# Three-part bf16 products, block-diagonal bias products and filling matmuls around the token-choice layer

## The chip, the core and the metric

The kernel runs on one core of a Trainium2 chip. A core has TensorE (PE, with its weight loads as PEld), VectorE (DVE), ScalarE (ACT), GpSimd (POOL) and a queue for transfers (SP). The metric is the device time of one execution in microseconds. "Before" is the kernel as it stands, "the change" the diff shown below.

## The reference, cut to what matters

Four pairs of layers work on x of shape (4, 512, 128), each pair a cross-attention over a context of 4 x 77 rows and then a mixture of experts, with x added back each time: `x = x + xattn_l(norm(x), ctx); x = x + ffn_l(norm(x))`. Three of these places matter here.

- **Layer 0's experts (token choice).** A gate gives each of 2048 tokens its two best of 8 experts; the weights are rescaled across the 4 batches at a position; then, per batch and expert, only the 256 highest of 512 tokens keep their weight (a selection with an exact threshold). The output is gelu(x W1 + b1) masked by the kept choices, times W2, plus the kept choices times b2.
- **Layer 1's attention (masked).** 16 heads of 8 numbers, biases on queries, keys and values, and an additive mask of 512 x 77.
- **Layer 2's attention.** The same shape without biases or mask.

Keys are folded beforehand: for each head G = Wk Wq (128 x 128), then M = G ctx (128 x 308), so that scores are M times x. To keep float32's precision at bf16's speed the kernel splits an operand into a high and a low bf16 part and adds three products: high x high, high x low, low x high.

## The kernel before, in words

Each engine has its own program, and semaphores order them. The order of the layers is a0 f0 a1 f1 a2 f2 a3 f3 (attention, experts). The stage around the change is f0, with the preparation of a1's keys inside it. In order:

**TensorE** (`pe_f0`): eight groups of three 128 x 512 bf16 products into the gelu; four transposes of the rescaled gates (bank 4, semaphore `r0["rt"]`); then `pe_prep(pe, 1)`; then, after `r0["sel"]` (the selection) and `m1["bqf"]`, `spread` (the selection spread over partitions into banks 0 to 3) and `down` (times W2, into banks 4 and 5), four batches each; after batch 1's `down` the transposes of a1's first norm (`pe_norm`). Then a1 begins with five filling matmuls (L308) and its twelve row-maximum steps (L714 and on).

`pe_prep(pe, 1)` holds: 32 bias products with one output column each (L366, float32, 8 partitions deep); four groups of four products G (L375, float32); 16 heads' products M, three bf16 matmuls of 308 columns each (L388 to L390), where head h waits until GpSimd has made the low part of head h - 2 (`R["ml"]`); 40 value products in float32 (L403: ten segments `SEGS` of 128 context rows per batch, 16 or 24 columns out); two float32 products for the bias row (L411, L412).

**ScalarE** (`act_prep`): copies each G and each M out twice, rounded and in float32 (L546 to L564), then the values (L571).

**GpSimd** (`pool_prep1`): splits the mask into three parts after its transfer (L623 to L637); makes G's and M's low parts (L641, L645); then, once both value copies are there, bias, mask and split of the values (L653 to L660), a few small operations on the bias row (L666 to L671) and four long products into `selq` (L674), which raise `m1["chain"]` to 7, on which a1 waits; then a1's first norm (`pool_norm`).

**VectorE** (`dve_f0`): rescales the gates, copies their transposes out of bank 4 (`RT`, L1720), finds 32 thresholds bit by bit in 31 rounds of four dependent instructions (L1727, L1729, L1731, L1733), then ties (L1736 to L1742) and raises `r0["sel"]`. After that it multiplies the gelu with the spread selection (`hidden_kept`, L1750), adds `down`'s result to x (`residual`, L1755), and runs a1's first norm in between.

**SP**: g1, ctxP (the context three times side by side), the mask and the selectors are loaded when a0 is done (L342 to L348); the weights `fw` come in 12 pieces during a0 and VectorE splits each into `fh` and `fl` (`dve_weights`, L1476 and L1478); `pw` holds float32 weights.

In f1's last batch TensorE's steps 20 to 23 of a2's preparation (`pe_prep_step`, L447) make a2's values by the same float32 products, ten per batch.

## Time and profile before

| | us |
|---|---|
| median of three runs | 1390.79 (1387.93 to 1393.49) |
| the profiled execution, its own time | 1394.15 |
| its span in the trace | 1392.4 |
| TensorE's mean granted clock | 0.894 of full |

The profile is of one execution; times in its rows are from the start of the span. [...]

### The profile page before, as it was taken

The numbers are of one execution on the slowest core, as the hardware profiler recorded it, in microseconds if no ns is written. First come the engines' busy times: TensorE is split into PE (matmuls) and PEld (weight loads), VectorE is DVE, ScalarE is ACT, GpSimd is POOL, SyncE is SP. The second block draws the span as 40 slices with busy tenths as digits, with TensorE's granted clock in tenths as the row PEclk, the third lists the DMA queues.
The fourth block names the chain that finished last, engine by engine and source line by source line (L and its number), as shares of the span: only waits on it lengthen the run. The fifth ranks groups of instructions, "written<-read, shape, count | busy, mean of one in ns | idle before, by whom it ended". The sixth has DMA issues, their size and how long they took to land.

```text
span 1392.4 us, 25240 instructions
## 1 busy us (share of the span) xinstructions
PE 1138.7 (82%) x9597; PEld 740.5 (53%) x9714; DVE 860.3 (62%) x2249; ACT 711.7 (51%) x1438; POOL 638.8 (46%) x642
## 2 busy tenths in 40 slices
PE   4478979989987799988799977668887969888766
PEld 2235555655655475544566744335554536656666
DVE  3666666777447823454577755447788765564498
ACT  2246756757763401444454424446866745555355
POOL 1235565656763451445322225433545554554356
PEclk9689999999995557999899989869999979999888
DMA  5000000000000100000000000000000000000000
GB/s 181 0 1 14 26 13 14 14 26 14 26 11 22 39 0 0 2 1 1 14 1 1 1 0 1 1 17 15 1 1 1 1 1 1 1 2 1 1 9 25
DMA packets 6180, 17.60 MB, mean 13 GB/s; under 512 B 1836, under 2 KB 2434, under 8 KB 5724
## 3 DMA queue, kind: packets, MB, share of 16 engines
q1 hardware_dynamic: 6060, 15.98, 3.8%
q8 instruction: 78, 1.28, 0.4%
q14 instruction: 42, 0.34, 0.1%
HBM read 14.85 MB, written 1.05 MB: 11 GB/s over the span
## 4 chain that ended last, share of the span: by engine, by line
PE 58%; DVE 21%; POOL 10%; ACT 5%; issue 5%; SPq 1%; DMA 0%; POOLq 0%; another core or an unknown queue 0%; DVEq 0%; ACTq 0%
POOL P L1006 4%; DVE xn L266 3%; PE ps L970 3%; DVE mx L728 3%; PE ps L1801 3%; PE ps L1958 2%; PE ps L1948 2%; PE ps L1949 2%; DVE mx L1164 2%; PE ps L1947 2%; PE ps L1227 2%; PE ps L1155 2%; POOL rstd L282 2%; PE ps L1229 2%; PE ps L1228 2%
## 5 line engine op out<-in xcount | busy, mean ns | idle before, releaser
L1006 POOL TENSOR_TENSOR P<-P 128x512 bf16<-128x512 f32 (+1 forms) x304 | 351.9, 1173 | 326.5 <-ACT P L991 325.3
L988 ACT ACTIVATE P<-ps 128x512 bf16<-128x512 f32 (+1 forms) x272 | 161.9, 595 | 95.3 <-PE ps L1229 32.1
L991 ACT ACTIVATE P<-ps 128x512 f32<-128x512 f32 (+1 forms) x272 | 161.8, 595 | 31.5 <-POOL P L1006 31.5
L1164 DVE TENSOR_REDUCE mx<-ps 128x1 f32<-128x589 f32 x128 | 97.1, 767 | 78.7 <-PE ps L1158 76.9
L728 DVE TENSOR_REDUCE mx<-ps 128x6 f32<-128x462 f32 x144 | 79.9, 581 | 75.1 <-PE ps L714 38.3
L266 DVE TENSOR_SCALAR xn<-x,mv,rstd 128x128 f32<-128x128 f32 x128 | 70.4, 611 | 28.9 <-POOL rstd L282 28.8
L2157 POOL TENSOR_SCALAR work<-work 128x512 f32<-128x512 f32 x36 | 35.0, 971 | 96.1 <-DVE work L2115 96.1
L1155 PE MATMUL ps<-work,xh 128*128 128x512 bf16 x123 | 50.1, 411 | 20.9 <-DVE mx L1164 10.6
L2195 PE MATMUL ps<-fh,xh 128*128 128x128 bf16 x256 | 50.2, 235 | 15.8 <-DVE x L2324 12.8
L2038 ACT ACTIVATE work<-ps,cols 128x512 f32<-128x512 f32 x72 | 47.4, 688 | 21.2 <-PE ps L1949 20.7
L825 PE MATMUL ps<-V,P 128*128 128x27 bf16 (+2 forms) x320 | 32.5, 175 | 30.4 <-POOL P L1006 30.2
L1948 PE MATMUL ps<-xl,fh 128*128 128x512 bf16 x140 | 55.3, 395 | 0.9 <-issue 0.4
L1949 PE MATMUL ps<-xh,fl 128*128 128x512 bf16 x142 | 55.6, 391 | 0.2
L1801 PE MATMUL ps<-pw,work 128*128 128x128 f32 x384 | 51.0, 277 | 5.1 <-DVE work L1897 5.1
L1856 ACT ACTIVATE work<-ps 128x512 f32<-128x512 f32 x48 | 28.3, 597 | 52.2 <-PE ps L1794 50.9
L1801 PEld LDWEIGHTS ps<-pw,work 128*128 128x128 f32 x384 | 48.1, 191 | 9.9 <-DVE work L1897 6.1
L714 PE MATMUL ps<-Mh,xh 128*128 128x462 bf16 x144 | 46.7, 359 | 7.8 <-DVE mx L728 7.2
L1947 PE MATMUL ps<-xh,fh 128*128 128x512 bf16 x133 | 52.2, 393 | 0.1
L1246 PE MATMUL ps<-V,P 128*128 128x65 bf16 (+1 forms) x384 | 45.5, 195 | 7.7 <-POOL P L1006 7.7
L317 ACT ACTIVATE xt<-ps 128x512 f32<-128x512 f32 x24 | 14.4, 600 | 71.8 <-PE ps L299 71.8
L286 POOL TENSOR_TENSOR xl<-xt,xh 128x512 bf16<-128x512 f32 x32 | 37.2, 1164 | 28.5 <-ACT xh L319 28.5
L825 PEld LDWEIGHTS ps<-V,P 128*128 128x128 bf16 (+1 forms) x320 | 27.1, 97 | 43.4 <-POOL P L1006 37.8
(426 smaller groups left out, 3781.7 us busy)
## 6 DMA issues: line engine op xcount, KB each, us to landing
work<-in_fw SPq DMA_DIRECT2D x12, 418.0 KB, 3.2
pw<-in_pw SPq DMA_DIRECT2D x1, 3264.0 KB, 12.4
attn<-in_selB SPq DMA_DIRECT2D x4, 308.0 KB, 3.7
x<-in_x SPq DMA_DIRECT2D x1, 1024.0 KB, 4.8
attn<-in_g SPq DMA_DIRECT2D x1, 1024.0 KB
out_x<-x SPq DMA_DIRECT2D x4, 256.0 KB, 2.1
attn<-in_g SPq DMA_DIRECT2D x1, 512.0 KB
V<-in_ctxP SPq DMA_DIRECT2D x1, 462.0 KB, 4.9
```

Of the source, the lines that this page charges most:

```text
L266: last = nc.vector.tensor_scalar(xn[:, j, :], src[:, j, :], mv[:, j, 0:1], rstd[:, j:j + 1], ALU.subtract, ALU.mult)
L728: nc.vector.tensor_reduce(mx[:, q, h0:h0 + n], bank(j % 2, n * KC).rearrange("p (h k) -> p h k", h=n), AX, ALU.max).then_inc(s["mx"], 1)
L825: nc.tensor.matmul(o, ph, vh, start=t == 0 and q % 2 == 0, stop=False, skip_group_check=True)
L988: nc.scalar.activation(Ph[n % 3][0:rows, :], src, ACT.Exp, **kw)
L991: nc.scalar.activation(Pf[n % 2][0:rows, :], src, ACT.Exp, **kw).then_inc(s["ex"], 1)
L1006: nc.gpsimd.tensor_tensor(Pl[n % 3][0:rows, :], Pf[n % 2][0:rows, :], Ph[n % 3][0:rows, :], ALU.subtract).then_inc(s["pl"], 1)
L1155: nc.tensor.matmul(bank(pair), xq, MX[:, h % 2, :], start=True, stop=True)
L1164: nc.vector.tensor_reduce(mx[:, q, h:h + 1], ps[:, p:p + 512 + KC], AX, ALU.max).then_inc(L[0]["mx"], 1)
L1801: last = nc.tensor.matmul(bank(5 + u % 2, 128, off=128 * q), hb[8 + u % 2][:, 128 * q:128 * q + 128], wdown(u), start=True, stop=True)
L1947: nc.tensor.matmul(o, wh, xh[:, b, :], start=True, stop=False)
L1948: nc.tensor.matmul(o, wh, xl[:, b, :], start=False, stop=False)
L1949: nc.tensor.matmul(o, wl, xh[:, b, :], start=False, stop=True).then_inc(s["h"], 1)
```

## The change

- **Bias products**: 32 products with one column become two with 16: the weights are Wq and Wk whole (128 x 128), the moving operand a block-diagonal matrix of the biases (`wqb`, a new transfer of 128 x 288).
- **Values of a1 and a2** (`pe_values3`): each float32 product becomes three bf16 ones. The context's parts come from `ch` and `cl` by six SBUF-to-SBUF transfers of pieces of 154 bytes (3,072 pieces) in place of one load; the weights' parts come as `fw("x", ...)`, by which each of the 12 pieces of weights grows from 836 to 878 columns.
- **`down` of f0**: the kept hidden values are split (`kept_h` by ScalarE, `kept_l` by VectorE), and W2 and b2 too; 12 float32 matmuls per batch become 32 bf16 ones. `spread(b + 2)` moves ahead of `down(b)`, a1's first `pe_norm` from after batch 1 to after batch 2, and VectorE's order is rewritten.
- **Filling matmuls** (bank 4 in place of 3): four after each head in a1's key preparation (64), 24 after the preparation; the five at the head of a1 are gone. The first of them waits until VectorE has copied bank 4.
- b2's parts are made by GpSimd early in a0; `in_mask`'s two loads count on `in_c`, so VectorE and ScalarE start after eleven small loads.

```diff
-FW = {"f0": 8 + 256, "f1": 8 + 1024 + 2048, "f2": 8 + 9 * 512, "f3": 16 + 2048}
+FW = {"f0": 8 + 256, "f1": 8 + 1024 + 2048, "f2": 8 + 9 * 512, "f3": 16 + 2048, "x": 2 * 128 + 256}
...
-        ctxP = V[:, 900:900 + B * 3 * KC]
+        ctxP3 = [V[:, o:o + B * 3 * KC // 2].bitcast(BF16) for o in (900, 1362)]
...
-                sp.dma_start(ctxP, A["ctxP"]).then_inc(m1["cp"], 16)
+                sp.dma_start(wqb, A["wqk"]).then_inc(R["gld"], 16)
+                sp.wait_ge(c0["xh"], 1)
+                sp.wait_ge(c0["xl"], 2)
+                for part, src in zip(ctxP3, (ch, cl)):
+                    for r in range(3):
+                        sp.dma_start(part.rearrange("p (b r k) -> p b r k", b=B, r=3)[:, :, r, :],
+                                     src[:].rearrange("p (b k) -> p b k", b=B)).then_inc(m1["cp"], 16)
...
+        GLD = [16, 48, 64, 80]
+        wqb = V[:, 3756:4044]
+        wqk, bdiag = wqb[:, 0:256], wqb[:, 256:288]
+
+        def pe_values3(o, l, b, seg):
+
+            w, off, h0, h1, at = seg
+            ph, pl = [part[:, 3 * KC * b + off:3 * KC * b + off + 128] for part in ctxP3]
+            vh, vl_ = [fw("x", 128 * (l - 1) + 8 * h0, 8 * (h1 - h0), part) for part in (fh, fl)]
+            nc.tensor.matmul(o, ph, vh, start=True, stop=False)
+            nc.tensor.matmul(o, ph, vl_, start=False, stop=False)
+            return nc.tensor.matmul(o, pl, vh, start=False, stop=True)
+
         def pe_prep(pe, l):
             kh, kl = keys_parts(l)
-            pe.wait_ge(R["gld"], 16 * (l + 1))
+            pe.wait_ge(R["gld"], GLD[l])
             J = DIM[l]
             if l == 1:
 
                 for i in range(2):
-                    for h in range(16):
-                        last = nc.tensor.matmul(bank(7, 1, off=16 * i + h), gw[0:8, 1 - i, h, :], bkq[:, i, h:h + 1],
-                                                start=True, stop=True)
+                    last = nc.tensor.matmul(bank(7, 16, off=16 * i), wqk[:, 128 * i:128 * i + 128], bdiag[:, 16 * i:16 * i + 16],
+                                            start=True, stop=True)
                 last.then_inc(m1["up"], 1)
             for g in range(NH[l] // 4):
                 if g >= 2:
@@ -388,21 +406,23 @@
                 nc.tensor.matmul(o, Gh[:, h, :], kh[:], start=True, stop=False)
                 nc.tensor.matmul(o, Gh[:, h, :], kl[:], start=False, stop=False)
                 nc.tensor.matmul(o, Gl[:, h, :], kh[:], start=False, stop=True).then_inc(R["mp"], 1)
+                if l == 1:
+                    if h == 0:
+                        pe.wait_ge(r0["ch"], 14)
+                    pe_keep_clock(pe, 4)
...
+                pe.wait_ge(m1["cp"], 16 * 7)
+                pe.wait_ge(fsp["lo"], B * STAGES_PER_BATCH + 1)
                 for b in range(B):
-                    for w, off, h0, h1, at in SEGS:
-                        last = nc.tensor.matmul(bank(5 + b // 2, 8 * (h1 - h0), off=8 * NSEG * (b % 2) + 8 * at),
-                                                ctxP[:, 3 * KC * b + off:3 * KC * b + off + 128], wv[:, 8 * h0:8 * h1],
-                                                start=True, stop=True)
+                    for seg in SEGS:
+                        last = pe_values3(bank(5 + b // 2, 8 * (seg[3] - seg[2]), off=8 * NSEG * (b % 2) + 8 * seg[4]), 1, b, seg)
...
-                    last = nc.tensor.matmul(bank(4, 8 * (h1 - h0), off=8 * at), ctxP[:, 3 * KC * b + off:3 * KC * b + off + 128],
-                                            pwv("wv2")[:, 8 * h0:8 * h1], start=True, stop=True)
+                    last = pe_values3(bank(4, 8 * (h1 - h0), off=8 * at), 2, b, (w, off, h0, h1, at))
...
+            pool.wait_ge(in_c, 16 * 11)
+            nc.gpsimd.tensor_copy(b2s[:, 0], b2raw).then_inc(const, 1)
+            pool.wait_ge(const, 7)
+            nc.gpsimd.tensor_tensor(b2s[:, 1], b2raw, b2s[:, 0], ALU.subtract).then_inc(const, 1)
...
+            pe_keep_clock(pe, 24)
...
             def down(b):
-                pe.wait_ge(r0d["hs"], 2 * b + 2)
+                pe.wait_ge(r0d["kl"], b + 1)
                 if b >= 2:
                     pe.wait_ge(done, s["first"] + b - 1)
                 for q in range(QT):
                     o = bank(4 + b % 2, 128, off=128 * q)
                     for g in range(2):
-                        nc.tensor.matmul(o, hs0[b % 2][:, g, 128 * q:128 * q + 128], pwv("w2_0")[:, 128 * g:128 * g + 128],
-                                         start=g == 0, stop=False)
-                    last = nc.tensor.matmul(o, self_[:, 128 * q:128 * q + 128], b2s[:, b, :], start=False, stop=True)
+                        kh, kl_ = [part[b][:, g, 128 * q:128 * q + 128] for part in (kept_h, kept_l)]
+                        wh, wl = [fw("x", 256 + 128 * g, 128, part) for part in (fh, fl)]
+                        nc.tensor.matmul(o, kh, wh, start=g == 0, stop=False)
+                        nc.tensor.matmul(o, kh, wl, start=False, stop=False)
+                        nc.tensor.matmul(o, kl_, wh, start=False, stop=False)
+                    nc.tensor.matmul(o, selb[:, 128 * q:128 * q + 128], b2s[:, 0, b, :], start=False, stop=False)
+                    last = nc.tensor.matmul(o, selb[:, 128 * q:128 * q + 128], b2s[:, 1, b, :], start=False, stop=True)
                 last.then_inc(r0d["o"], 1)
 
             spread(0)
             spread(1)
             for b in range(B):
+                if b + 2 < B:
+                    spread(b + 2)
                 down(b)
-                if b < B - 2:
-                    spread(b + 2)
-                if b == 1:
+                if b == 2:
...
+            for b in range(B):
+                act.wait_ge(r0d["hs"], 2 * b + 2)
+                nc.scalar.activation(kept_h[b], hs0[b % 2], ACT.Copy).then_inc(r0d["kh"], 1)
...
-                        dve.wait_ge(r0d["o"], b - 1)
+                        dve.wait_ge(r0d["kl"], b - 1)
                     nc.vector.tensor_tensor(hs0[b % 2][:, g, :], G0[:, b, g, :], bank(2 * (b % 2) + g), ALU.mult).then_inc(r0d["hs"], 1)
+
+            def hidden_low(b):
+                dve.wait_ge(r0d["kh"], b + 1)
+                nc.vector.tensor_tensor(kept_l[b], hs0[b % 2], kept_h[b], ALU.subtract).then_inc(r0d["kl"], 1)
...
             hidden_kept(0)
             hidden_kept(1)
+            hidden_low(0)
+            hidden_kept(2)
+            hidden_low(1)
             residual(0)
             dve_stats(dve, norm_of(2, 0))
-            hidden_kept(2)
+            hidden_kept(3)
+            hidden_low(2)
+            residual(1)
             dve_scale(dve, norm_of(2, 0))
-            residual(1)
-            hidden_kept(3)
+            hidden_low(3)
...
-                    if i == 1:
-                        pe_keep_clock(pe, 6)
...
+    bd = np.zeros((16, 8, 2, 16), f)
+    for h in range(16):
+        bd[h, :, 0, h], bd[h, :, 1, h] = bk[h], bq[h]
+    t["wqk"] = np.concatenate([I["L1_xattn_Wq"], I["L1_xattn_Wk"], bd.reshape(128, 32)], 1)
```

## Rows read from the trace of the kernel before

**Rows 1.** The chain of waits, 412 to 552 us: start, length, engine, output and line.

```profile
434.41 13.24 PE ps L366 x64
...
478.62 16.89 PE ps L403 x80
...
510.65 4.48 POOL attn L674 x2
...
533.85 2.34 PE ps L308 x5
```

**Rows 2.** Windows of the stage: length, busy PE, PEld, DVE, ACT, POOL, granted clock, DMA.

```profile
455.70:478.40 22.70, 13.72 (x49) 5.00 (x49) 20.47 (x81) 13.81 (x32) 12.42 (x16) 0.50 0.19 60
...
498.60:533.80 35.20, 34.42 (x108) 24.39 (x110) 9.43 (x25) 1.23 (x2) 18.18 (x17) 0.50 0.00 0
```

**Rows 3.** VectorE's timeline, 435 to 500 us: start, length, what, idle before.

```profile
435.28 0.15 DVE L1727 TENSOR_TENSOR th<-th,bits 32x1 int32<-32x1 int32 x1
...
453.15 0.48 DVE L1733 TENSOR_TENSOR th<-th 32x1 f32<-32x1 f32 x1
...
479.65 0.73 DVE L1736 TENSOR_SCALAR_CACHE_REDUCE aT<-work,th 32x512 f32<-32x512 f32 x1
...
483.84 0.41 DVE L1742 CAST P<-aT 32x512 bf16<-32x512 f32 x1
499.28 2.48 DVE L1750 TENSOR_TENSOR work<-work,ps 128x512 f32<-128x512 f32 x4 [15.03 <-PE ps L1635]
```

**Rows 4.** GpSimd's timeline, 452 to 516 us.

```profile
452.47 1.15 POOL L641 TENSOR_TENSOR Gl<-P,Gh 128x512 bf16<-128x512 f32 x1 [0.55 <-ACT P L550]
...
496.12 1.02 POOL L653 TENSOR_TENSOR aT<-aT,bvx 128x400 f32<-128x400 f32 x1 [15.71 <-ACT P L571]
...
506.22 8.91 POOL L674 TENSOR_TENSOR attn<-cxf,delta 32x1232 bf16<-32x1232 f32 x4
```

**Rows 5.** Windows where the granted clock rises and falls.

```profile
427.00:428.00 1.00, 1.00 (x3) 0.31 (x3) 0.93 (x3) 0.40 (x1) 0.85 (x3) 0.50 0.00 0
428.00:429.00 1.00, 0.93 (x4) 0.20 (x2) 0.96 (x2) 0.68 (x2) 1.00 (x1) 0.96 0.00 0
434.40:435.40 1.00, 1.00 (x9) 1.00 (x8) 0.86 (x3) 0.00 (x0) 0.00 (x0) 0.76 0.00 0
```

**Rows 6.** TensorE's timeline: small bf16 matmuls of a1's values at full clock.

```profile
554.65 0.17 PE L826 MATMUL ps<-V,P 128*128 128x18 bf16 x1
...
554.68 0.17 PE L827 MATMUL ps<-V,P 128*128 128x18 bf16 x1
```

**Rows 7.** The low parts of the weights, by line: shortest, median, longest.

```profile
L1478 DVE TENSOR_TENSOR fl<-work,fh x12: 1028/1030/1870, 114.1 to 390.1; 128x836 bf16<-128x836 f32 x12
```

**Rows 8.** TensorE's timeline: 128-column bf16 matmuls of f3 at half clock.

```profile
1352.07 0.31 PE L2196 MATMUL ps<-fl,xh 128*128 128x128 bf16 x1
1352.18 0.31 PE L2197 MATMUL ps<-fh,xl 128*128 128x128 bf16 x1
```

**Rows 9.** A window four microseconds on in the same run of matmuls.

```profile
1357.00:1358.00 1.00, 1.00 (x28) 1.00 (x26) 1.00 (x6) 0.98 (x4) 1.00 (x1) 1.00 0.00 0
```

**Rows 10.** ScalarE's timeline, 519 us.

```profile
519.50 0.63 ACT L319 ACTIVATE xh<-xt 128x512 bf16<-128x512 f32 x1
```

**Rows 11.** The chain of waits in f1, from 765 us.

```profile
788.60 2.14 PE ps L447 x20
```

**Rows 12.** Window of f1's last batch, the four value steps in it.

```profile
773.00:812.00 39.00, 37.03 (x270) 29.08 (x275) 25.06 (x82) 14.04 (x26) 9.38 (x16) 1.00 0.01 2
```

**Rows 13.** Transfers, 7 to 9 us: packets, and their share of 16 engines.

```profile
DMA packets 764, 0.19 MB, mean 97 GB/s; under 512 B 604, under 2 KB 730, under 8 KB 764
...
q1 hardware_dynamic: 764, 0.19, 47.5%
```

**Rows 14.** GpSimd's timeline in a0: idle before.

```profile
88.50 1.15 POOL L1006 TENSOR_TENSOR P<-P 128x512 bf16<-128x512 f32 x1 [15.46 <-ACT P L991]
```

**Rows 15.** The chain of waits, 0 to 60 us.

```profile
10.05 5.43 DMA attn<-in_g
```

More of the change, by code:

```diff
@@ L52 @@
 _at = 0
-for _n, _w in (("wv0", 512), ("wv1", 128), ("wv2", 128), ("wv3", 1024), ("wo0", 512), ("wo1", 128), ("wo2", 128), ("wo3", 1024),
-               ("w2_0", 256), ("sw3", 512), ("w3", 1024), ("w2_2", 1152)):
+for _n, _w in (("wv0", 512), ("wv3", 1024), ("wo0", 512), ("wo1", 128), ("wo2", 128), ("wo3", 1024),
+               ("sw3", 512), ("w3", 1024), ("w2_2", 1152)):
     PW[_n] = (_at, _w)
@@ L307, in pe_keep_clock @@
             for _ in range(n):
-                nc.tensor.matmul(bank(3), ones[:, 0:128], ones[:], start=True, stop=True)
+                nc.tensor.matmul(bank(4), ones[:, 0:128], ones[:], start=True, stop=True)
         def act_norm(act, m):
@@ L1531, in fw @@
         def fw(f, off, n, part=fh):
-            return part[:, FOFF[f"f{f}"] + off:FOFF[f"f{f}"] + off + n]
+            at = FOFF[f if f == "x" else f"f{f}"] + off
+            return part[:, at:at + n]
         def pe_router(pe, f, b):
@@ L1594, in build @@
         junk = work[0:32, 4608:5120]
+        kept_h, kept_l = [[work[:, 1024 * b + 512 * i:1024 * b + 512 * i + 512].bitcast(BF16).rearrange("p (g s) -> p g s", g=2)
+                           for b in range(B)] for i in range(2)]
         hs0 = [work[:, o:o + 1024].rearrange("p (g s) -> p g s", g=2) for o in (5120, 4096)]
@@ L1719, in dve_f0 @@
             dve.wait_ge(r0["rt"], 1)
+            dve.wait_ge(const, 8)
             lk(nc.vector.tensor_copy(RT, bank(4, S, 32)))
+            assert k[0] == 14, k[0]
             lk(nc.vector.memset(th[:], 0.0))
             thi = th[:, :].bitcast(I32)
-            dve.wait_ge(in_c, 16 * 9)
+            dve.wait_ge(in_c, 16 * 11)
             for i in range(BITS):
@@ L2374, in _ @@
                 sp.wait_ge(done, F[3]["first"] + b + 1)
-                sp.dma_start(out[:, b], x[:, b]).then_inc(out_s, 16)
-            sp.wait_ge(out_s, 16 * B)
+                sp.dma_start(out[:, b], x[:, b]).then_inc(x_dma, 16)
+            sp.wait_ge(x_dma, 16 * (B + 1))
         @block.gpsimd
```

39 lines of the change are left out of this document (18 added, 21 removed).

## Prediction

> **What bounds the kernel now.** I read the chain of waits first, because a stage is worth only what it holds of the path to the end; then the windows of that stretch for the clock; then each engine's timeline in it, to see who is ready before it is asked.
>
> The chain [rows 1] passes between 434 and 536 us through TensorE nearly without a break: 13.24 us of one-column bias products, the key preparation, 16.89 us of float32 values, GpSimd's long products, the float32 `down` and the five filling matmuls, which end at 536.19. [...] And VectorE has its selection ready at 483.84 + 0.41 = 484.25, but idles 15.03 us until 499.28, because `spread` stands behind the whole preparation on TensorE's queue [rows 3]. GpSimd begins with the values at 496.12 and ends `selq` at 515.13, 19.0 us later [rows 4]. So TensorE's float32 work holds back two chains; once it shrinks, VectorE's selection is what ends last.
>
> **The bias products** go from 64 passes in 13.24 us to 4 passes of the shape of the value products, 16.89 / 80 = 0.21 us each [rows 1]: 0.84 us. Everything in the preparation starts 12.4 us earlier; the key products, at 455.7 before [rows 2], start at about 443.3.
>
> **The key stage with its fillers.** Before, 22.70 us for eight pairs of heads [rows 2], 2.84 us a pair, with TensorE busy for 13.72 us in it: it waits for the loop TensorE, ScalarE, GpSimd. A filler costs 2.34 / 5 = 0.47 us at half clock [rows 1], so a pair gets 8 x 0.47 = 3.74 us on top of its own 1.6 (busy time less the overlap of its ends), 5.3 us, all on TensorE's queue. At full clock that is 2.65 us, about the loop's own length, which loses some 0.3 us by the faster products. When does the clock rise? In f0's first products it is 0.50 up to 428 and 0.96 in the microsecond after, some four microseconds into a dense row of 512-column bf16 matmuls that starts at 423.99 [rows 5]. The fillers make the queue as dense. I take one pair at 5.3 and seven at 2.6: 23.5 us, ending at 466.8. If the clock never rose, eight pairs would cost 42.4 us.
>
> **The values**: 80 float32 passes become 120 bf16 ones. Small bf16 matmuls at full clock start 0.03 us apart [rows 6]; at 0.025 to 0.03 that is 3.0 to 3.6 us, at half clock about 6. They end at 470.0, 25 us earlier than before. The two bias-row products (2.8 us at half clock, 495.3 to 498.1, so 1.4) and the 24 fillers (24 x 0.23 = 5.6) follow, until 477, when TensorE idles until the selection. These 24 are hidden by that idle time; without it they would cost their 5.6 us, at half clock 11.
>
> **GpSimd** can start at 470.6 after ScalarE's copy, and its 19.0 us [rows 4] end at 489.6. That is earlier than a1's first norm needs it (at about 501 below). But it now runs beside VectorE's 31 rounds, 479.65 - 435.28 = 44.4 us, 1.43 each [rows 3]. Row 453.15 shows the price: L1733, of 0.15 us as a rule, took 0.48 and ended at 453.63, while GpSimd's L641 ran from 452.47 to 453.62 [rows 3, 4]. The same in the weights' low parts, 1.03 us alone and 1.87 at worst [rows 7]: a VectorE instruction with two inputs in SBUF waits for the end of GpSimd's. From 470.6 on about six rounds are left. Beside operations of about 0.9 us a round is stretched to 1.9, some +0.5 each; beside `selq`'s products of 2.2 us to 2.2. That makes +3 for the rounds, and for the ties after them (4.6 us, two or more instructions that can be held for up to 2.2 us each) +3 more. I take the selection at 490 instead of 484.25; both ends are 484.5 (no collision) and 493 (every instruction loses its turn).
>
> [...]
>
> **After the selection** (S). Before, from the first `spread` at about 498.6 to 536.19, 37.6 us. Now per batch: `hidden_kept` 2 x 0.62 [rows 3]; `hidden_low` on 1024 columns, from 1.03 on 836 [rows 7], 1.25; `residual` 0.7; once the norm's statistics 1.3 and scale 1.1, as between 508.95 and 517.66 before. VectorE thus has 4 x 3.2 + 2.4 = 15.2 us to do. `down` is 32 matmuls that start 0.11 us apart at half clock [rows 8], 3.4 us, half of it at full. In f3 such a run starts at half clock and is at 1.00 after some five microseconds [rows 9], so I let batch 0 run at half and the others at full. Laid out in order: first `hidden_kept` S + 1.0 to 2.3, the second to 3.5, low 0 to 4.9, kept 2 to 6.2, low 1 to 7.4; `down` 0 from 5.0 to 8.4; residual 0 to 9.3, statistics 10.6, kept 3 11.9, low 2 13.1, residual 1 13.8, scale 14.9, low 3 16.1; `down` 3 from 16.3 to 18.2, when a1's first maximum step may start. ScalarE's `kept_h` (1.1 us for 1024 columns, from 0.63 for 512 [rows 10]) lies beside the second `hidden_kept`. So a1 starts at 490 + 18.6 = 508.6 instead of 536.2: **-27.6 us**. All at half clock it would be 22 us after S, all at full 17.
>
> [...]
>
> **a2's values in f1**: 2.14 us on the chain [rows 11], four times; 30 bf16 matmuls at 0.03 are 0.8. **-5.4 us**, if nothing else in those units is due at once; VectorE has room in them, 25.06 of 39 us busy in the batch [rows 12].
>
> **What costs.** The pieces of weights grow by 5%, 12 x (0.05 + 0.03) = 1.0 us of VectorE in a0; I take +0.5. The 3,072 small pieces: 764 packets took 0.475 x 16 x 2 us = 15.2 us of engine time, 0.020 each [rows 13], so 3,072 x 0.020 / 16 = 3.8 us ahead of the mask, less the 4.9 us of the load they replace: nothing. b2's split (two operations, under 2 us) lies in GpSimd's 15.46 us of idle time before a0's first parts [rows 14]. Two more loads ahead of VectorE's start (0.8 us) lie beside g0's load, on which TensorE waits until 15.48 [rows 15]. The five fillers at the head of a1 are in the 27.6.
>
> **Sum**: -27.6 - 5.4 + 0.5 = -32.5. The profiled execution took 1394.15 us (1.75 around its span): 1361.7. It lies 3.4 above the median of the runs, 1390.79: 1358.3.
>
> **Rivals.** (1) *The clock stays low*: the fillers, in 308-column company and with waits between, do not raise it. For it: 35 us of busy float32 did not [rows 2]. Against it: these are 512-column bf16 as at 428 [rows 5]. Then the keys end at 443.3 + 42.4 = 485.7, values 6 later, bias rows 2.8, fillers 11: 505.5, where `spread` can start; 22 us later, 527.5, a1 starts, its first steps slow too (+3). Gain 6 + 5: about 1380. Chance 0.12. (2) *No collision*: S = 484.5 and `down` at full clock: a1 at 502, -34 - 5.4: 1351. Chance 0.15. (3) *The collision is worse*, S at 495, or f1 gives nothing: 1363 to 1368. Chance 0.13. (4) *The small pieces are slow, and the kernel gets slower.* The mask is queued behind them, and GpSimd does its 6 us of splitting before the first low part of G, needed at 438. If a piece costs t, the mask lands at about 419 + 3,072 t / 16. At 0.27 us a piece it lands at 471, everything after is 38 us late, and the gain is gone; above that the kernel is slower, at 0.35 by 15 us: 1406. For it: packets of over 2 KB take 0.1 to 0.2 us. Against it: the small ones took 0.020 [rows 13]. Chance 0.03. (5) *The change doesn't do what it says* on the path, as TensorE is not what ends last: then only f1's 5 us and some of the preparation count, 1383. VectorE's 15.03 us of idle time speak against it [rows 3]. Chance 0.03. The forecast, 1352 to 1364, keeps 0.54.
>
> About 0.5%, 7 us, is what a measurement of this kernel can tell from no change. All but (4) and part of (5) are beyond it: faster 0.94, same 0.03, slower 0.03. The range must reach (2) and (3), and part of (1): 1347 to 1373.
>
> **What would show it.** After: L366 four passes in about 0.8 us; the granted clock 1.00 in most of the key stage and 0.50 when `spread` starts; TensorE idle for 8 us or more before `spread`; rounds of 1.9 and 2.2 us in VectorE's last six; the selection at 487 to 493; a1's first maximum step 27 us earlier; L447 under 1 us. It would be wrong if the clock stayed at 0.50 in the key stage, or if GpSimd's chain, not VectorE's, released a1's first norm.

## The result, and where the time went

The changed kernel takes 1374.63 us (median of 4 runs, 1373.54 to 1377.08) against 1392.14 for the kernel before, measured along with it: ratio 0.9877, 95% interval 0.9856 to 0.9898. Faster by 17.5 us, where 32.5 were forecast and the range ended at 1373. The two profiled executions differ by 19.7 us (1374.43 against 1394.15), and the steps below are made up between these two.

Each row of the table is the start of the same VectorE or TensorE instruction in the two timelines; the selection's row is the end of its last instruction. The forecast charged 0.5 us to a0 in its sum alone, so the last column has it only from f1's last batch on.

| mark | before | after | ahead by | forecast |
|---|---|---|---|---|
| copy of RT, behind a0 | 434.44 | 431.19 | 3.3 | 0 |
| selection ends | 484.25 | 490.85 | -6.6 | -5.75 |
| TensorE's first maximum step of a1 | 535.99 | 514.28 | 21.7 | 27.6 |
| a1, norm statistics of a later batch | 612.63 | 592.95 | 19.7 | 27.6 |
| f1's last batch | 830.42 | 806.19 | 24.2 | 32.5 |
| f2's last batch | 1115.55 | 1092.48 | 23.1 | 32.5 |
| a3, norm statistics of a later batch | 1179.92 | 1160.12 | 19.8 | 32.5 |

TensorE's preparation does what was forecast, and a little better. Its timeline after the change (start, length, line, operands, count, idle time before and what ended it):

```profile
431.00 0.57 PE L384 MATMUL ps<-V 128*128 128x16 f32 x4
...
439.07 0.44 PE L406 MATMUL ps<-ch,Gh 128*128 128x308 bf16 x1
...
460.84 0.17 PE L373 MATMUL ps<-fh,V 128*128 128x16 bf16 x1
460.87 0.17 PE L374 MATMUL ps<-fl,V 128*128 128x16 bf16 x1
...
463.86 0.77 PE L431 MATMUL ps<-ctxT,P 128*128 128x308 f32 x2
...
465.27 5.35 PE L308 MATMUL ps<-ones 128*128 128x512 bf16 x24
490.92 2.31 PE L1662 MATMUL ps<-P,expd 32*128 32x512 bf16 x5 [20.30 <-DVE P L1778]
```

A float32 product has two rows in these views: 4 for the two bias products here, 64 for the 32 of before and 80 for the 40 values [rows 1]. A row lasts longer than the distance to the next start: 0.17 us at 460.84 and 460.87. The bias products take 0.57 us in place of 13.24 [rows 1]; the keys 21.8 us; the values 3.0 in place of 16.89. Then TensorE is idle for 20.30 us and is released by VectorE's `P`, the end of the selection. So VectorE sets the start of `spread`, as forecast. What it does meanwhile is the first of the two surprises (VectorE: instructions of two of the 31 rounds and the end, then the first and the last of the residual sums behind `down`):

```profile
475.04 1.96 DVE L1769 TENSOR_TENSOR th<-th 32x1 f32<-32x1 f32 x1
477.03 2.17 DVE L1763 TENSOR_TENSOR th<-th,bits 32x1 int32<-32x1 int32 x1
479.24 0.73 DVE L1765 TENSOR_SCALAR_CACHE_REDUCE work<-work,th 32x512 f32<-32x512 f32 x1
...
480.25 1.16 DVE L1769 TENSOR_TENSOR th<-th 32x1 f32<-32x1 f32 x1
481.45 2.19 DVE L1763 TENSOR_TENSOR th<-th,bits 32x1 int32<-32x1 int32 x1
...
490.44 0.41 DVE L1778 CAST P<-aT 32x512 bf16<-32x512 f32 x1
...
499.72 0.69 DVE L1795 TENSOR_TENSOR x<-ps,x 128x512 f32<-128x512 f32 x1 [1.93 <-PE ps L1677]
...
514.38 0.69 DVE L1795 TENSOR_TENSOR x<-ps,x 128x512 f32<-128x512 f32 x1 [4.53 <-PE ps L1677]
```

GpSimd at that time runs `selq`:

```profile
474.73 8.91 POOL L693 TENSOR_TENSOR attn<-cxf,delta 32x1232 bf16<-32x1232 f32 x4
```

In the two rounds that lie beside it, two instructions of 0.15 us each are held, each until one of `selq`'s four products ends: 6.9 us for the four. Fourteen others, held beside GpSimd's low parts and its operations on the values, lose 4.5 us. All 62 of them exceed 0.15 us by 11.4 us together; the 31 of L1733 and 31 of L1727 did by 1.6 before. The difference is the whole of the 59.7 us from RT to the selection's end, against 49.8.

The second surprise is `down`. The windows of the stage (length, busy PE, PEld, DVE, ACT, POOL, granted clock as a share of full speed, DMA):

```profile
440.00:460.00 20.00, 20.00 (x107) 9.99 (x105) 18.18 (x66) 14.16 (x31) 11.76 (x16) 0.94 0.21 68
475.00:485.00 10.00, 0.00 (x0) 0.00 (x0) 9.65 (x13) 0.00 (x0) 8.63 (x4) 0.50 0.00 0
...
500.00:505.00 5.00, 5.00 (x37) 2.97 (x36) 4.09 (x14) 1.06 (x1) 1.23 (x2) 0.50 0.00 0
505.00:510.00 5.00, 5.00 (x37) 3.37 (x35) 3.40 (x7) 0.00 (x0) 0.00 (x0) 0.50 0.00 0
...
520.00:525.00 5.00, 4.82 (x26) 2.05 (x26) 3.51 (x6) 0.00 (x0) 0.00 (x0) 1.00 0.01 3
```

The fillers do raise the clock in the keys (0.94 over 20 us; 0.50 before, [rows 2]; and 0.50 without fillers, in e3 below). In `down` it stays at 0.50 through all four batches, although TensorE is busy nearly without a break from 495.3 to 514.3. And a quarter of a batch has this shape:

```profile
495.32 0.29 PE L1673 MATMUL ps<-fh,work 128*128 128x128 bf16 x1 [1.66 <-DVE work L1790]
...
495.82 0.31 PE L1675 MATMUL ps<-fh,work 128*128 128x128 bf16 x1
496.07 0.28 PE L1676 MATMUL ps<-b2s,P 32*128 32x128 bf16 x1
496.15 0.31 PE L1677 MATMUL ps<-b2s,P 32*128 32x128 bf16 x1
496.39 0.29 PE L1673 MATMUL ps<-fh,work 128*128 128x128 bf16 x1
...
514.28 0.56 PE L733 MATMUL ps<-Mh,xh 128*128 128x462 bf16 x1
```

From one quarter's first matmul to the next is 1.07 us (495.32 to 496.39), where eight at the 0.107 between equals (495.50 to 495.82 for three) would be 0.86: the starts before and behind the pair with 32 rows are 0.25 and 0.24 apart. From the selection's end to a1's first maximum step at 514.28 it is 23.4 us; 18.6 were forecast.

### The profile page after: what moved, and what is told of

It reads as the page before. It is cut to its first block, busy times and chain, and to the rows that moved or that the text cites. A ratio compares the mean times of both kernels' runs of the same rounds, so it can differ in the third digit from the quotient of the medians.

```text
span 1372.6 us, 25642 instructions
## 1 busy us (share of the span) xinstructions
PE 1116.9 (81%) x9848; PEld 703.9 (51%) x9848; DVE 874.4 (64%) x2253; ACT 717.6 (52%) x1442; POOL 641.2 (47%) x644
## 3 DMA queue, kind: packets, MB, share of 16 engines
HBM read 14.52 MB, written 1.05 MB: 11 GB/s over the span
## 4 chain that ended last, share of the span: by engine, by line
PE 56%; DVE 26%; POOL 8%; ACT 4%; issue 4%; SPq 1%; DMA 0%; POOLq 0%; DVEq 0%; ACTq 0%
POOL P L1025 4%; DVE xn L266 3%; PE ps L989 3%; DVE mx L747 3%; PE ps L1845 3%; PE ps L2002 3%; PE ps L1991 2%; PE ps L1992 2%; DVE mx L1183 2%; PE ps L1993 2%; DVE work L1765 2%; PE ps L1174 2%; PE ps L1245 2%; POOL rstd L282 2%; PE ps L1248 2%
## 5 line engine op out<-in xcount | busy, mean ns | idle before, releaser
L2082 ACT ACTIVATE work<-ps,cols 128x512 f32<-128x512 f32 x72 | 47.4, 688 | 21.1 <-PE ps L1993 20.6
L844 PE MATMUL ps<-V,P 128*128 128x27 bf16 (+2 forms) x320 | 32.5, 175 | 30.4 <-POOL P L1025 30.2
L1991 PE MATMUL ps<-xh,fh 128*128 128x512 bf16 x144 | 56.9, 395 | 0.0
L280 POOL TENSOR_TENSOR veps<-mv,epst 128x4 f32<-128x4 f32 x40 | 8.0, 201 | 102.1 <-DVE mv L256 102.1
L1845 PEld LDWEIGHTS ps<-pw,work 128*128 128x128 f32 x384 | 48.1, 191 | 9.8 <-DVE work L1941 6.1
L1245 PE MATMUL ps<-xh,work 128*128 128x512 bf16 x128 | 49.2, 384 | 2.5 <-ACT P L1010 1.8
```

What stands on the lines that cost most here:

```text
L1245: nc.tensor.matmul(o, mh, xh[:, b, :], start=True, stop=False)
L1845: last = nc.tensor.matmul(bank(5 + u % 2, 128, off=128 * q), hb[8 + u % 2][:, 128 * q:128 * q + 128], wdown(u), start=True, stop=True)
L1991: nc.tensor.matmul(o, wh, xh[:, b, :], start=True, stop=False)
```

## The experiments

Each run also has a run of the kernel before on its chip; ratios are to that. Columns: the stretch from the copy of RT to the selection's end, then from there to TensorE's first maximum step of a1.

| kernel | median us | ratio (95%) | RT to end | end to a1 |
|---|---|---|---|---|
| changed | 1374.63 | 0.9877 (0.9856 to 0.9898) | 59.7 | 23.4 |
| e1_fill | 1372.72 | 0.9869 (0.9843 to 0.9896) | 59.7 | 23.2 |
| e2_noport | 1370.92 | 0.9843 (0.9814 to 0.9872) | 55.5 | 23.4 |
| e3_nofill | 1375.30 | 0.9885 (0.9861 to 0.9910) | 59.1 | 23.4 |
| e4_both | 1368.61 | 0.9849 (0.9819 to 0.9878) | 56.6 | 22.8 |
| e5_nob2 | 1366.8, one run | | 59.7 | 17.0 |
| e6_bias | 1382.92 | 0.9922 (0.9892 to 0.9952) | 53.3 | 37.1 |
| e7_selq | 1360.48 | 0.9775 (0.9756 to 0.9795) | 49.6 | 22.0 |
| e8_awake | 1360.59 | 0.9769 (0.9748 to 0.9791) | 49.7 | 20.6 |
| e9_b2first | 1355.45 | 0.9751 (0.9731 to 0.9771) | 49.6 | 18.8 |
| e10_b2fill | 1355.90 | 0.9754 (0.9736 to 0.9772) | 49.6 | 15.6 |
| e11_a1fill | 1354.90 | 0.9745 (0.9726 to 0.9765) | 49.6 | 15.6 |
| e12_swap | 1356.67 | 0.9758 (0.9741 to 0.9775) | 49.7 | 17.6 |

**e1_fill: more fillers up to the selection.**

```
-            pe_keep_clock(pe, 24)
+            pe_keep_clock(pe, 109)
```

> The changed kernel with 109 filling matmuls behind the key preparation in place of 24, so that TensorE stays busy over the 20.3 us in which it otherwise waits for the selection. Theory A (the clock that fell in that wait is the reason why the path after the selection took 23.4 us and not 18.6): the granted clock is 1.00 from the first spread on, the selection still ends at about 490.9, a1's first maximum step starts 5 to 6 us earlier and a1's first scores lose nothing, so 6 to 8 us less than the changed kernel's 1374.6: about 1367. Rival B (that stretch is VectorE's own work and transfers of control): clock up, time the same within 2 us. Rival C: the 109 run past the selection and cost as much as they give.

Its windows behind the selection (end at 488.92):

```profile
485.00:490.00 5.00, 3.01 (x13) 1.02 (x12) 4.24 (x9) 0.00 (x0) 0.00 (x0) 1.00 0.00 0
490.00:495.00 5.00, 2.62 (x18) 1.43 (x17) 4.90 (x8) 2.58 (x3) 0.00 (x0) 0.68 0.00 0
495.00:500.00 5.00, 5.00 (x35) 2.92 (x34) 2.99 (x12) 0.59 (x1) 0.20 (x1) 0.50 0.00 0
```

TensorE has two idle pieces of some 1.95 us, one in front of `spread` and one in front of `down`. The clock is still 1.00 through the first, and falls in the second (0.89 from 491 to 492, then 0.50). `down` has 0.50 again and the stretch is 23.2 us. Fillers that end before the hand-over buy nothing; the time is within the intervals of the changed kernel's.

**e2_noport: rounds whose instructions read one tensor of SBUF.**

```
-  tensor_tensor(thi[:, 1:2], thi[:, 0:1], bits[:, i:i + 1], ALU.bitwise_or)
+  tensor_scalar(thi[:, 1:2], thi[:, 0:1], 1 << (BITS - 1 - i), None, ALU.bitwise_or)
-  tensor_tensor(th[:, 0:1], th[:, 0:1], th[:, 3:4], ALU.max)
+  tensor_scalar(th[:, 0:1], th[:, 3:4], th[:, 0:1], None, ALU.max)
```

> The changed kernel with the two VectorE instructions of each selection round that read two SBUF tensors (or, max) written with one SBUF tensor and a scalar (an immediate, a [32,1] operand). Theory A (they wait for GpSimd's instruction to end, which made 31 rounds 54.2 us long instead of about 42.6): no round is stretched, all take 1.38 to 1.40 us, the selection ends 10 us earlier at about 481, and the kernel gains 8 to 10 us: about 1365. [...] Rival C: the selection ends earlier but GpSimd's selq, which ends at 483.6, or the low parts made during it hold the path: gain under 4 us.

Every round now takes 1.42 us, with GpSimd beside it or not. But the ties that follow meet `selq`. VectorE, then GpSimd, in this kernel:

```profile
479.38 2.52 DVE L1774 TENSOR_SCALAR work<-work,th 32x512 f32<-32x512 f32 x1
481.94 3.15 DVE L1775 TENSOR_TENSOR_SCAN work<-ones,work 32x512 f32<-32x512 bf16 x1
485.12 2.58 DVE L1776 SCALAR_TENSOR_TENSOR work<-work,th 32x512 f32<-32x512 f32 x1
```

```profile
477.15 10.00 POOL L693 TENSOR_TENSOR attn<-cxf,delta 32x1232 bf16<-32x1232 f32 x4
```

They take 0.47, 1.21 and 0.74 us undisturbed (in the changed kernel, from 487.20 on, behind `selq`). Of 10 us saved in the rounds 5.8 are lost in the ties: the collision moved rather than went. The first of the three has one input in SBUF. It took 2.52 us beside a product of `selq`, where the one-input instructions of 32x1 in the rounds were not held once: 0.20 us at most in all 31. What sets the two apart no run here shows.

**e3_nofill: none of the 88 fillers.**

```
-                    pe_keep_clock(pe, 4)
-            pe_keep_clock(pe, 24)
```

> The changed kernel without any of its 88 filling matmuls. Theory A (they buy nothing on the path: the key stage is not what ends last, and the clock they raise is lost again before the selection): the key stage runs at half clock for 22.7 us, the values about 6 us, GpSimd starts its value products some 4 us later; the selection moves by less than 3 us either way, the rest is as it was: 1371 to 1378. Rival B (the fillers carry part of the gain): 1380 or more.

1375.30, the changed kernel's time. The granted clock is 0.50 in its keys (440 to 460 us), and its values come later, but the selection ends last either way. All 88 fillers are worth nothing here, because what they speed up is not on the path.

**e4_both: the rounds of e2 and 70 fillers.** The edits are those of e1 and e2, with 70 in place of 109.

> The changed kernel with both edits: rounds that read one SBUF tensor, and 70 filling matmuls behind the preparation, which end at about 480.5, when the selection ends too. If both theories hold: selection at 481, clock 1.00 from there, a1 starts 15 us earlier than in the changed kernel: about 1358 to 1361. If only the rounds gain: 1366. If the clock alone: 1368.

56.6 us and 22.8: e2's gain, with the ties still held, and no more from the fillers than in e1.

**e5_nob2: `down` without b2.** This kernel leaves out the two products of b2, and so its share of the result.

```
-  nc.tensor.matmul(o, selb[:, 128 * q:128 * q + 128], b2s[:, 0, b, :], start=False, stop=False)
-  last = nc.tensor.matmul(o, selb[:, 128 * q:128 * q + 128], b2s[:, 1, b, :], start=False, stop=True)
```

> The changed kernel without the two 32-row products of b2 in down (b2's share is left out). Theory A, the 32-row pair is what makes down dear and keeps the clock low: in the changed kernel each quarter of down took 1.075 us, of which six 128-row matmuls are 0.64 and the pair 0.43; without it a batch takes 2.6 us in place of 4.3, the granted clock is 1.00 soon after the first batch, and from the end of the selection to the first maximum step of a1 it is about 18 us in place of 23.4. Rival B, the clock falls in the idle time before down and returns only with wider products: the batches take 2.6 us at half clock, the clock is still 0.50 up to a1's scores, and the stretch is about 20 us. Rival C, VectorE's own work sets the stretch: it stays within 1 us of 23.4.

17.0 us in place of 23.4, with the clock at its lower level up to 506.1, twelve matmuls before the end of `down` (window of this kernel):

```profile
495.00:500.00 5.00, 5.00 (x42) 3.97 (x40) 4.61 (x15) 1.06 (x1) 0.66 (x2) 0.50 0.01 3
```

So rival B holds, with a larger gain than it gave: the pair costs 6.4 us of the stretch, 1.6 a batch, 0.4 a quarter. Half of that is the two products themselves at the pitch of equals (0.21 us). About 0.6 of the 6.4 us is the clock's rise (estimated: twelve matmuls at 0.055 us in place of 0.107). Without the pair the clock is still 0.50 for nearly all of `down`, so the pair alone is not what holds it down. This is one execution of a kernel that leaves work out.

**e6_bias: the bias products alone, on the kernel before.**

```
+                sp.dma_start(wqb, A["wqk"]).then_inc(R["gld"], 16)
-                    for h in range(16):
-                        last = nc.tensor.matmul(bank(7, 1, off=16 * i + h), gw[0:8, 1 - i, h, :], bkq[:, i, h:h + 1], ...)
+                    last = nc.tensor.matmul(bank(7, 16, off=16 * i), wqk[:, 128 * i:128 * i + 128], bdiag[:, 16 * i:16 * i + 16], ...)
```

> The kernel before with the block-diagonal bias products alone (and their one transfer). Theory A, the bias products were worth their length wherever the path goes through TensorE: L366 takes under 1 us in place of 13.24, spread starts at about 486 in place of 498.6, just behind the selection at 484.25, and a1 starts 12.4 us earlier: 12 us faster than before, 1379 against 1391. Then the rest of the change has brought 5 us, which is f1's part, and its a1 part nothing. Rival B, the earlier start of GpSimd's chain collides with the selection's last rounds as in the whole change: the selection ends at 488 to 490, the gain is 8 to 9 us. Rival C, the clock's phase eats it: under 6 us.

In its profile everything from a2 on runs 14.3 us ahead of the kernel before; by the runs' ratio it is about 11. Its timeline on TensorE:

```profile
469.78 9.76 PE L407 MATMUL ps<-pw,V 128*128 128x24 f32 x45
...
485.51 1.88 PE L1639 MATMUL ps<-P,expd 32*128 32x512 bf16 x4 [3.44 <-DVE P L1746]
```

TensorE already waits for the selection here, 3.44 us, with the values still in float32. From this point on, whatever shortens the values only lengthens that wait, and it moves GpSimd's chain from the ties into the rounds. Here GpSimd's operations on the values begin at 480.15, beside the ties:

```profile
480.30 1.96 DVE L1743 TENSOR_TENSOR_SCAN work<-ones,work 32x512 f32<-32x512 bf16 x1
...
484.43 1.02 DVE L1746 CAST P<-aT 32x512 bf16<-32x512 f32 x1
```

The scan takes 1.21 us undisturbed and the cast 0.41; the ties lose 2.0 us and the rounds 3.2 in place of 1.6, which makes 53.3 us from RT to the selection's end, against 59.7 in the whole change. That is rival B's collision, at 3.5 us. What `down` in bf16 and its new order are worth, with the five filling matmuls at the head of a1 gone, shows behind it: VectorE's first maximum of a1 comes 38.3 us after the selection here and 25.2 in the whole change, 13.1 sooner (2.1 of it the five), of which the longer selection takes 6.3 back. This run is also the control for f1: it is 14.3 us ahead at the marks before and behind f1's last batch, while the whole change goes from 19.75 to 24.23.

**e7_selq: as e2, and `selq`'s products on ScalarE.**

```
-            for b in range(B):
-                last = nc.gpsimd.tensor_tensor(selq[b][96:128, :]..., bqf..., delta[96:128, 0:16]..., ALU.mult)
+                for h in range(16):
+                    last = nc.scalar.activation(attn[96:128, :, 128:744].bitcast(BF16)[:, :, h * KC:(h + 1) * KC],
+                                                bqf.rearrange("p (b k) -> p b k", b=B), ACT.Identity,
+                                                scale=delta[96:128, h:h + 1])
```

> The changed kernel with rounds whose instructions have one SBUF tensor each (as e2_noport), and with selq's products on ScalarE, 16 activations, in place of GpSimd's four. e2's rounds took 1.425 us each, exactly as undisturbed, but three of its tie instructions (2.52, 3.15, 2.58 us against 0.47, 1.21, 0.74) lay beside selq and gave 5.8 us back. Theory A, GpSimd's two-input products are all that held the selection: from the copy of RT to the end of the selection it is 49.8 us, as in the kernel before, in place of 59.7; a1 starts 9 to 10 us earlier than in the changed kernel and the time is about 1365. Rival B, something other than GpSimd's operations stretches the ties (TensorE's or ScalarE's traffic): 53 to 56 us as in e2. Rival C, the collision moves on to hidden_low, or ScalarE's selq is late for hidden_kept: the stretch after the selection grows by what the selection gained.

VectorE's ties and ScalarE's new work in it:

```profile
475.82 0.47 DVE L1775 TENSOR_SCALAR work<-work,th 32x512 f32<-32x512 f32 x1
476.33 1.22 DVE L1776 TENSOR_TENSOR_SCAN work<-ones,work 32x512 f32<-32x512 bf16 x1
477.58 0.74 DVE L1777 SCALAR_TENSOR_TENSOR work<-work,th 32x512 f32<-32x512 f32 x1
```

```profile
473.31 7.12 ACT L597 ACTIVATE attn<-cxf,delta 32x308 bf16<-32x308 f32 x16 [8.87 <-POOL cxf L697]
```

49.6 us, the length it had before the change (49.8), and a time 14 us under the changed kernel's by the medians; 10 of them are the selection's, 1.5 the stretch behind it, where the clock rises to 1.00 at 499 in this profile, within the last batch. The rest lies behind a1 and differs between executions: one stretch between two norms behind f2 takes 41.1 us in the profiles of e7, e9 and e10 and 44.0 in those of the changed kernel, e8, e11 and e12. That GpSimd's work beside VectorE is the whole of the selection's loss is shown, by the two edits together; e2, with the first alone, leaves 5.8 us of it.

**e8_awake: e7 with fillers up to the selection's end and 8 in front of `down`.**

```
-            pe_keep_clock(pe, 24)
+            pe_keep_clock(pe, 74)
...
+                if b == 0:
+                    pe_keep_clock(pe, 8)
                 down(b)
```

> e7_selq with 74 fillers behind the preparation in place of 24, up to about the selection's end, and 8 more between the first spreads and down of batch 0, so that TensorE has no idle time over about 2 us before down. In e1_fill the granted clock was 1.00 up to 490 and fell to 0.50 soon after the fillers' end, before down. Theory A, idle time is what drops the clock: it stays at 1.00 in down, whose batches take 2.2 to 2.6 us in place of 4.3, and from the end of the selection to a1's first maximum step it is 18 to 19 us in place of 23.4; the time is 4 to 5 us under e7's. Rival B, down's own products (128 columns, with a 32-row pair) do not hold the clock: it falls to 0.50 within down, and the stretch stays at 22 us or more; the time is that of e7 within 2 us.

The clock is 1.00 through `down` 0 and 1 and falls to 0.50 within the third batch, at 493.4 (the expectation of e10, below, puts this before the last batch): 20.6 us against 22.0, and the median is e7's. TensorE had been idle for 1.37 us before that batch.

**e9_b2first: b2's products ahead of the wide ones.** All eight of a batch stand together; for the first two batches right behind the first `spread`s.

```
+            def bias(b):
+                if b >= 2:
+                    pe.wait_ge(done, s["first"] + b - 1)
+                for q in range(QT):
+                    for i in range(2):
+                        nc.tensor.matmul(bank(4 + b % 2, 128, off=128 * q), selb[...], b2s[:, i, b, :],
+                                         start=q == 0 and i == 0, stop=False, ...)
             spread(1)
+            bias(0)
+            bias(1)
...
+                if b >= 2:
+                    bias(b)
                 down(b)
```

> e7_selq with the 32-row products of b2 ahead of a batch's 24 wide ones in down (all four quarters together; those of batches 0 and 1 straight behind the first spreads, where TensorE waits), in place of a pair inside every quarter. Same products, same result. Theory A, each change between 128 rows and 32 rows of the array is what costs (0.43 us a quarter against 0.21 for two matmuls of the same width): a batch's wide products take 2.6 us at half clock as in e5_nob2, the stretch from the selection's end to a1's first maximum step is 18 to 19.5 us in place of 23.4, and the time is 4 us under e7's: about 1356.5. Rival B, the 32-row products themselves are slow wherever they stand: the stretch is over 21 us.

```profile
483.46 1.91 PE L1670 MATMUL ps<-b2s,P 32*128 32x128 bf16 x16
...
492.49 1.03 PE L1670 MATMUL ps<-b2s,P 32*128 32x128 bf16 x8
```

Sixteen of the small products take 1.9 us together and eight 1.03, 0.107 from start to start in the sixteen (1.91 less the last one's 0.31), so they are no slower than wide ones of the same columns; 18.8 us for the stretch. The clock is 0.50 in all of `down`, so this compares with the changed kernel's 23.4, 4.7 us more, rather than with e7, whose clock rose. By the rows, two things make up the 4.7. One is the changes from 128 rows to 32 and back, two in every quarter, 16 x 0.21 = 3.4 us. The other is that the sixteen products of batches 0 and 1 stand where TensorE waited, 16 x 0.107 = 1.7. The split is an estimate; no run has one without the other. With 1355.45 us this is 19 us under the changed kernel by the medians, 17.5 by the ratios, with the same products.

**e10_b2fill: e9 with 74 fillers and 6 in front of `down`** (in bank 6).

> e9_b2first with 74 fillers up to the selection and 6 before down, as e8_awake has them. In e8 the clock stayed at 1.00 through down 0 to 2 and fell before the last batch; it won nothing, since batches 0 to 2 were then waited for no more by VectorE and the last one took 4.3 us again. Theory A, VectorE's own work plus one batch is the floor: the stretch is 17 to 18 us, the time within 1.5 us of e9's. Rival B, with the clock kept through all four batches, 3 us under e9's.

The profiled execution has what rival B asked for:

```profile
485.00:490.00 5.00, 4.11 (x58) 3.24 (x58) 4.82 (x15) 1.24 (x2) 0.16 (x1) 1.00 0.00 0
490.00:495.00 5.00, 2.84 (x40) 2.40 (x41) 5.00 (x10) 1.66 (x3) 1.07 (x2) 1.00 0.02 5
495.00:500.00 5.00, 4.91 (x43) 2.85 (x41) 3.17 (x6) 0.63 (x1) 1.16 (x1) 1.00 0.00 0
```

All of `down` at 1.00 and 15.6 us, 3.2 less than e9; this execution took 1350.88 us. But the five executions run from 1350.88 to 1358.01 and their median, 1355.90, is e9's. The fillers can hold the clock but do not always: e12 below has the same instructions up to the end of f2 as e11, and its clock fell within `down`.

**e11_a1fill: fillers around the first transposes of the maxima.**

```
+            if l == 1:
+                pe_keep_clock(pe, 8)
             shift(0)
+            if l == 1:
+                pe_keep_clock(pe, 5)
```

> e10_b2fill with 8 fillers behind a1's first twelve maximum steps and 5 behind the transposes of the maxima, where TensorE is idle for 1.9 and 1.1 us. In e7_selq the first eleven score products after it started 0.43 us apart and the next 0.21. Theory A, the idle time drops the clock: the scores start at 1.00 and a1's first batch gains 2 to 2.5 us, the time is about 2 us under e10's. Rival B, the fillers stand in the way of the transposes or the clock falls anyway: no gain, or up to 1 us lost.

In e9 and e10 a1's first scores ran at full clock without them (1.00 from 510 on in both), so there was nothing to repair: a1's first batch takes 30.3 us in both, 30.6 in e11, 32.9 in e7. No gain.

**e12_swap: e11, and at the end of f2 a down product ahead of a3's transposes.**

```
-            pe_norm(pe, norm_behind(B - 1))
             pe_down2(pe, G2 - 2)
+            pe_norm(pe, norm_behind(B - 1))
```

> e11_a1fill with the last-but-one down product of f2 ahead of a3's first transposes on TensorE's queue. In the changed kernel TensorE is idle for 3.70 us there, waiting for the norm's scale, which VectorE ends late beside GpSimd's addition (3.44 us for four instructions that took 0.63 in the kernel before), and then runs 16 passes of down at half clock, 3.04 us. Theory A, the idle time and what it does to the clock are the 2 us that a3's start loses against the kernel before: a3's first maximum step comes 1.5 us earlier, and 1.5 us of the time. Rival B, the earlier product brings GpSimd's next addition into the scale: no gain or a loss of up to 1.5 us.

The product moved up, but GpSimd's additions stretched VectorE's scale as before (3.45 us), and a3's first maximum step comes 0.2 us earlier. Up to there this kernel is e11, instruction by instruction, and yet its `down` lost the clock (windows of e12):

```profile
490.00:495.00 5.00, 2.77 (x37) 2.38 (x36) 4.96 (x14) 1.06 (x1) 1.23 (x2) 0.91 0.00 2
495.00:500.00 5.00, 5.00 (x38) 3.87 (x37) 1.77 (x3) 1.23 (x2) 1.16 (x1) 0.50 0.01 3
```

The stretch is 17.6 us here and 15.6 in e11: two microseconds between executions of the same code. The 0.63 us that the text gives the scale in the kernel before is the record of one of its four instructions; the four end some 2.4 us after the first began.

## Why the prediction was wrong, step by step

**What bounds the stage: right.** TensorE's float32 work was what ended last, and VectorE's selection is now (the 20.30 us). The bias term, -12.4, is right: 0.57 us for 13.24, and e6, which has it alone, gains 14 us in its profile and 11 by its runs.

**The fillers in the keys and the values: right in size, and worth nothing.** 21.8 us and 3.0 against 23.5 and 3.0 to 3.6. e3 without the fillers has the same time, and e6 already waits for the selection with float32 values. The forecast saw that TensorE would be idle before the selection (13 us, from 477 to 490; measured 20.3), but counted the collision as a small cost of it.

**The selection: the first step that failed.** "About six rounds are left ... that makes +3 for the rounds, and for the ties +3 more": 5.75 forecast, 9.85 measured. The mechanism was right, and e7 removes all of it. What was mis-sized is how often it strikes a round, and from when on: GpSimd began with the values at 464.6 and not at 470.6, and the rounds beside the low parts, for which the forecast had nothing, lost 0.8 us more than before. The forecast stretched a round beside `selq` to the length of one GpSimd product, 2.2 us. But a round has two instructions with two inputs in SBUF, and each waits for the end of a product of its own: the round of 475.04 lost 1.8 and 2.0 us. The rounds lost 9.8 us more than before where 3 were forecast (3 and 3 make 6, of which the forecast took 5.75). The ties, given 3 us, lost none; GpSimd was done at 483.64, 2.6 us before they began. The upper end of 493, with every instruction held, no run shows: in e2 three of the ties are held, for 5.8 us, and the rounds are not. That the selection's end, 490.85, lies so near the 490 of the forecast is luck: a0 ended 3.3 us earlier and the selection took 4.1 longer.

**After the selection: the second step that failed.** "I let batch 0 run at half and the others at full": 18.6 us forecast, 23.4 measured. Two terms of it. `down` never reached the full clock; the run of f3 from which I took it [rows 9] did after five microseconds, this one did not in nineteen (e5's did after twelve, e7's after fifteen). And a batch at half clock was given 3.4 us from the pitch of 128-column matmuls [rows 8] alone and takes 4.3, as each quarter changes to 32 rows and back. e5 measures the pair at 6.4 us of the stretch at half clock; e10 shows 15.6 us with the clock held and the pair out of the quarters. With neither mended it is 23.4, with the pair left out 17.0 (e5), with it grouped 18.8 (e9), with the clock held through two batches and part of the third 20.6 (e8).

**f1: right in size.** -5.4 forecast; the first step of ten values takes 0.90 us (30 bf16 matmuls, 768.69 to 769.59, clock 1.00) in place of 2.14 [rows 11], and between the marks around f1's last batch the lead grows by 4.5 us, in e6 not at all. By the next norm's statistics 1.1 of them are gone (838.63 against 861.75), in every kernel with the whole change and not in e6, so 3.4 us are what lasts; the cause of the 1.1 is open.

**What was not in the sum.** a0 is 3.3 us ahead when it ends, of which 1.9 are there when its first batch starts. Just before a0's end (the last norm's statistics, 415.36 before) the lead over the one profile of before is 1.1 to 6.7 us in the twelve profiles of the experiments, among edits that don't touch a0, so a spread of that size lies between executions; how much of it is the change's, no edit here tells apart. Against it, a1 gives back 2.0 us, in its first batch, where its clock is 0.54 to 0.60 between 527 and 535 and that of the kernel before was 1.00; a2 to f2 gives back 1.1, and a3's beginning 3.3. With -32.5 + 4.1 (selection) + 4.8 (`down`) + 0.9 (f1) + 6.4 (given back) - 3.8 (a0, 3.3 ahead where 0.5 of loss was forecast) this makes -20.1, and the two profiles differ by 19.7.

**a3: open in its cause.** The first two matmul rows at its start on TensorE, in the changed kernel:

```profile
1100.14 0.66 PE L299 MATMUL ps<-identf,xn 128*128 128x128 f32 x4 [3.70 <-DVE xn L266]
1100.63 3.04 PE L2002 MATMUL ps<-pw,work 128*128 128x128 f32 x16
```

VectorE's scale, for which they wait:

```profile
1096.64 3.44 DVE L266 TENSOR_SCALAR xn<-xn,mv,rstd 128x128 f32<-128x128 f32 x4
```

And TensorE in the kernel before:

```profile
1122.26 0.66 PE L299 MATMUL ps<-identf,xn 128*128 128x128 f32 x4 [1.09 <-DVE xn L266]
1122.75 1.95 PE L1958 MATMUL ps<-pw,work 128*128 128x128 f32 x16
```

GpSimd in the changed kernel, beside VectorE's scale:

```profile
1097.27 2.72 POOL L2196 TENSOR_TENSOR x<-P,x 128x512 f32<-128x512 f32 x2
```

By the rows: in the kernel before, TensorE's product in front of this ran at a clock of 0.50 (1.87 us from 1119.30), and GpSimd's second addition began at 1122.42, after the scale (2.50 us, to 1122.21); in the changed kernel that product ran at 1.00 (1.05 us from 1095.38), both additions lie beside the scale, which takes 3.44 us, TensorE is idle for 3.70 us and runs the next sixteen passes in 3.04 us in place of 1.95, with the clock at 0.63 from 1101 to 1102 and then at 0.50. From the last statistics of f2 to that mark of a3 it takes 67.6 us in the changed kernel and in all experiments on it, and 64.4 in the kernel before and in e6. So it goes with what e6 lacks and not with the execution. Of the 3.3 us, 2.0 lie before a3's first maximum step. e12 tried one edit there and moved 0.2 us; the chain is read from the rows, not shown.

**The rivals.** "The clock stays low" was right for `down` and wrong for the keys, and gave 1380; "the collision is worse", 1363 to 1368, had the right sign and named one of the two terms. The time lies between the two, outside the range, because both came true in part and I had priced each alone. Small pieces of the transfer did no harm: between 411 and 425 us 3,560 packets took 48.1% of the time of 16 engines, 0.030 us each with the larger ones among them, and GpSimd's first operation on the mask starts at 423.34 without a wait, 3.25 us ahead of before, about as much as a0's end is.

## What to carry to other kernels

When an engine is freed on the path, look at what its followers will now run beside: here VectorE instructions of 0.15 us with two SBUF inputs waited for the end of the GpSimd instruction beside them, up to 2.19 us, 11.4 us over the 62 of the changed kernel, so count instructions and not rounds. Write them with one SBUF input where that can be done (0.14 and 0.20 us in every round of e2), and give the work to an idle engine beside which VectorE is not held (ScalarE took `selq` in 7.1 us, and the ties beside it took their 0.47, 1.22 and 0.74; both together took 14 us off the kernel). Keep matmuls of few rows together and away from those that are waited for (0.4 us for the pair in each quarter, 1.03 for the eight of a batch together in e9). And do not credit the full clock behind an idle stretch: here 20.30 us of it were followed by 19 us at 0.50, and some 2 us of it in front of `down`'s third batch by 1.00 in e10 and e11 and by 0.50 in e12; take the last batch at half clock unless a trace of that very code shows otherwise.

## What the runs showed of the hardware that I had not expected

- Between 128-row and 32-row bf16 matmuls of 128 columns the starts are 0.24 to 0.25 us apart at half clock (the changed kernel, from 495.82 on), where equals are 0.107 apart; at full clock a quarter with the pair takes 0.65 us (e8), with equals 0.055 apart. The extra is about 0.2 us for the two changes at either clock (1.07 us less eight at 0.107, 0.65 less eight at 0.055).
- TensorE busy with 128-column bf16 matmuls for 19 us in `down` (and for 15 in e9) left the granted clock at 0.50, where those of f3, from 1352.0 on, had raised it to 1.00 by 1357 [rows 9]. In e5 it rose 12 us after `down` began, in e7 15 us. In each of them `down` also has two matmuls of `spread` and four transposes in between.
- In e8 a window with 3.63 of 5 us busy ended at the low clock and in e10 one with 2.84 of 5 stayed at 1.00. e11 and e12 ran the same instructions up to there: 2.73 of 5 us stayed at 1.00, 2.77 of 5 ended at 0.50. So it is not the code alone; what decides these runs don't show.
- A collision with GpSimd also stretches a VectorE instruction with one SBUF input (0.47 to 2.52 us for 32x512 in e2, the cast of 32x512 from 0.41 to 1.02 in e6), but none of the 32x1 ones (0.14 and 0.20 us in all 31 rounds of e2).
